# Softmax denominators of a block-tiled attention, gathered as rows of 64 queries and inverted there

## The chip, the core and the metric

One core of one Trainium2 chip runs the whole program in one launch. The metric is device time in microseconds (us) of that launch. TensorE is called PE (and PEld for its weight loads), VectorE DVE, ScalarE ACT, GpSimd POOL. SP is the engine that here only issues DMAs, each a transfer between DRAM and the on-chip memory or within it.

## What is computed

A "macaron" layer over 2 sequences of 2048 tokens with 256 features: half a mixture-of-experts feed-forward block, attention, and the same half block again. The change lies in the attention only:

```
paths = sigmoid(x @ Wp + bp)                      # 8 heads x 5 depths for each token
agree = pq * pk + (1 - pq) * (1 - pk)
sim   = cumprod(agree, -1).sum(-1) / 5            # a score for each query and key
sim   = where(mask, -inf, sim)                    # causal
attn  = softmax(sim, -1)
ctx   = attn @ V                                  # V = x @ Wv, 8 heads of 32
out   = ctx @ Wo
```

## The kernel before, in words

The attention runs in chunks of 512 queries: 4 chunks in each of the 2 sequences, n = 0 to 7 (c = n % 4). In a chunk there are two groups g of 4 heads, and in a group a step j for each tile of 128 keys up to the diagonal, 4(c+1) steps; over both sequences 160 steps, numbered q. A step makes the scores of 4 heads transposed (keys on partitions, queries along the row) on PE in two halves of 2 heads (`scores`, L1441; on the diagonal also a mask, L1445), their exponentials on ACT into a ring of tiles `probs` (L1550), and then on PE the product with V into the bank `cx` (`contexts`, L1462).

The denominator of a query is the sum of its exponentials over all keys. DVE adds the tiles of two neighbouring steps (a pair; L1723), and `ones` (L1473) multiplies each pair's sum by a 128x32 stationary of ones, 512 queries at a time: the bank `dn` then holds each head's denominator 32 times, on the 32 partitions of that head. Every such product of 32-bit numbers stands in the trace as two MATMUL and two LDWEIGHTS, and the four heads go to four column groups of the array that work side by side. PE's order around a pair is: first half of the scores of step q+1, `ones` of the pair that began three steps before, second half of the scores, `contexts` of step q.

When a group is done, ACT copies `dn` to `dd` (128x512, L1557), DVE inverts it in two halves of 256 (`recip`, L1695), and DVE multiplies the product with V by it into `heads` (`divide`, L1708); for the first chunk of a sequence `keep` (L1689) copies the product aside first. `output` (L1411) is the product with Wo.

What DVE does beside the pair sums is set by the table `PIECES`: for each chunk, after which pair sum which piece comes (`combine`, `stats`, `norm`, `read`, `mono`, `high`, `low`, `queries`, `keep`, `recip`, `divide`, `add`). `read` is the sum of a projected tile and a bias that frees the bank `misc` for PE. `mono`, `high`, `low` and `queries` make the features of the next chunk's keys and queries in `Kf` and `Qf`. SP turns these by DMA transposes into `KT` (L1301) and `QT` (L1308), 4 transfers each for a chunk, in `turn_features`; the first scores of a chunk wait for both. All DMAs of the attention are issued by SP, in program order, and a wait on SP holds everything behind it.

The feed-forward weight half `w1_first` is loaded once and used by both blocks; `moe` is a tile of its own through which the first block's rows come in.

Of the kernel before, what the change touches and what calls it, by code (L numbers as in the profile page):

```python
# [23 lines left out]
ALU = mybir.AluOpType  # L24
# [23 lines left out]
QC = SEQ // CH  # L48
MASKED = -30000.0
# [24 lines left out]
def macaron(nc, x, Wp, bp, Wv, Wo, nw, nb, wg, inter_w, inter_b, output_w, output_b,  # L74
# [6 lines left out]
    moe_rows = nc.dram_tensor("moe_rows", [TOKENS + CAP, D], F32).ap()  # L81

    with ExitStack() as top:
        def sb(name, shape, dt=F32):
# [7 lines left out]
            ones16=sb("ones16", [P, P], F16), ones32=sb("ones32", [P, DH]),  # L92
            minus_half=sb("minus_half", [P, 2 * TT]), act_idle=sb("act_idle", [P, 1]),
# [16 lines left out]
        first_ffn_and_attention(nc, mem, constant_args, ffn_args, (Wp, bp, Wv, Wo, moe_rows))  # L110
# [60 lines left out]
def constant_programs(nc, ctx, sems, mem, bank, made, wg, res_coef, nw, nb, inter_b, res_inter_b, res_inter_w,  # L171
# [27 lines left out]
    def gpsimd(pool):  # L199
# [6 lines left out]
        pool.memset(mem["ones32"][:], 1.0)  # L206

        pool.memset(mem["wgc"][:, :, NG:DH], 0.0)
        pool.memset(mem["minus_half"][:], -0.5)
        pool.wait_ge(filled, 5)  # L210
# [9 lines left out]
        pool.memset(mem["same_expert"][:, :, 0:1], 0.0)  # L220
        pool.iota(ids[:], pattern=[[P, NT]], base=TOKENS, channel_multiplier=1).then_inc(filled, 1)
        pool.iota(ranks[:], pattern=[[-1, NE]], base=NE, channel_multiplier=0).then_inc(filled, 1)
        pool.wait_ge(filled, 9)
# [176 lines left out]
def ffn_programs(nc, ctx, sems, mem, layer, x_tiles, x_in, res_w1, res_w2, res_b2, inter_w, output_w, output_b, slots_in,  # L400
# [526 lines left out]
    def scalar(act, beside=None):  # L927
# [35 lines left out]
        for i, (parts, raw) in enumerate(pieces):  # L963
            act.wait_ge(w_in[i], 16)
# [140 lines left out]
P_RING = 5  # L1105

TURNS = TT * 16

LATE_REST = 1920
# [11 lines left out]
def summed_pair(c, g, j):  # L1121

    return (c, g) != (QC - 1, NG2 - 1) or j < TT * c + 2

# [21 lines left out]
     2: [("read", 2, 2), ("read", 2, 3), ("keep", 0, 0)], 3: [("recip", 0, 0, 0), ("recip", 0, 0, 1), ("mono", 2)]},  # L1146
    {0: [("divide", 0, 0), ("keep", 0, 1), ("read", 3, 0), ("high", 2)], 1: [("read", 3, 1), ("low", 2)],
     2: [("read", 3, 2), ("queries", 2)], 3: [("read", 3, 3), ("recip", 0, 1, 0), ("recip", 0, 1, 1)],
     4: [("divide", 0, 1)], 5: [("recip", 1, 0, 0)], 6: [("add", 0, 0), ("recip", 1, 0, 1)],
     7: [("divide", 1, 0), ("add", 0, 1)]},  # L1150
    {1: [("recip", 1, 1, 0)], 2: [("recip", 1, 1, 1), ("divide", 1, 1)], 3: [("mono", 3)], 4: [("high", 3)],
     5: [("low", 3), ("queries", 3)], 6: [("add", 1, 0), ("combine", 4)], 7: [("add", 1, 1), ("recip", 2, 0, 0)],
     8: [("recip", 2, 0, 1)], 9: [("divide", 2, 0)], 10: [("stats", 4)], 11: [("norm", 4), ("combine", 5)]},
    {1: [("read", 4, 0), ("recip", 2, 1, 0)], 2: [("read", 4, 1), ("recip", 2, 1, 1)],
# [19 lines left out]
]  # L1174


def attention_programs(nc, ctx, sems, mem, ffn, Wp, bp, Wv, Wo, moe_rows):

# [66 lines left out]
    for q, (b, c, g, j) in enumerate(steps):  # L1247
        if not summed_pair(c, g, j):
            ones_at.setdefault((q, "behind"), q)
        elif j % 2 == 0:  # L1250
            ones_at.setdefault((q + 3, "between"), q)
# [531 lines left out]
```

## Time and profile before

| what | value |
|---|---|
| time, median of 3 runs | 1198.21 us (1197.65 to 1198.96) |
| the profiled execution | 1198.53 us, of it 1196.2 us from the first to the last instruction |
| PE busy | 1167.2 us (98%) |
| DVE busy | 882.7 us (74%) |
| ACT busy | 686.2 us (57%) |
| mean granted TensorE clock | 0.997 |

The profile is of one execution. Its rows give for each instruction a start and a duration; overlapping matmuls each carry their own latency, so the time that PE needs for a group is read from the start of one group to the start of the next, not from its busy time. An idle time in brackets stands ahead of the instruction that ended it, with what released it. Times in the views count from the first instruction; the attention proper (its steps) runs from about 409 to 800 us.

### The profile page before, as it was taken

The page shows a single profiled execution, that of the slowest core. Times are in us where ns is not written, and L with a number is a line of the kernel's source. Part 1 is how long each engine was busy: PE and PEld are TensorE (multiplying, and loading weights), DVE is VectorE, ACT ScalarE, POOL GpSimd, SP SyncE. Part 2 cuts the span into 40 slices and gives each one's busy share as a digit, 9 for nine tenths or more (in the row PEclk, how much of TensorE's full clock was granted, in tenths as well). Part 3 has the DMA queues.
Part 4 walks back from the last instruction along what each step waited for, and adds up shares of the span by engine and source line. Part 5 has one row for each costly group of instructions (what it writes and reads, how often), then busy time and mean ns, then how long its engine had stood idle before and what let it go on. Part 6 is the DMA issues. An engine that isn't in the chain of part 4 may idle for free. (4 is left out here: it accounts for less than half of the span.)

```text
span 1196.2 us, 29633 instructions
## 1 busy us (share of the span) xinstructions
PE 1167.2 (98%) x11741; PEld 866.6 (72%) x11741; DVE 882.7 (74%) x1927; ACT 686.2 (57%) x998; POOL 274.5 (23%) x322
## 2 busy tenths in 40 slices
PE   7999999999999999999999999979999999999998
PEld 6888899999989744434353443338888989898987
DVE  6867478888867886878779776667865459788774
ACT  5454455445444577787868778755554445544543
POOL 4651711121121000001100000015625501223422
PEclk9999999999999999999999999999999999999999
DMA  9702234444203563320554040016113415645522
GB/s 290 210 1 97 99 98 163 132 145 160 94 27 99 92 83 60 49 60 3 90 73 73 2 67 7 3 48 153 37 36 120 155 54 155 155 126 149 124 56 54
DMA packets 144996, 110.66 MB, mean 93 GB/s; under 512 B 73132, under 2 KB 132856, under 8 KB 144888
## 3 DMA queue, kind: packets, MB, share of 16 engines
q1 hardware_dynamic: 135672, 92.27, 29.5%
q0 software_dynamic: 9216, 16.85, 6.2%
q8 instruction: 79, 1.29, 0.5%
q14 instruction: 29, 0.24, 0.1%
HBM read 57.59 MB, written 34.73 MB: 77 GB/s over the span
## 5 line engine op out<-in xcount | busy, mean ns | idle before, releaser
L301 ACT ACTIVATE f_h<-f_up,vecT 128x512 f32<-128x512 f32 x256 | 176.5, 689 | 376.4 <-PE f_up L290 372.8
L1550 ACT ACTIVATE a_probs<-a_S 128x1024 f32<-128x1024 f32 (+3 forms) x320 | 273.1, 899 | 63.8 <-PE a_S L1445 31.4
L311 DVE TENSOR_TENSOR f_h_lo<-f_h,f_h_hi 128x512 fp32r<-128x512 f32 x256 | 176.1, 690 | 131.5 <-ACT f_h_hi L301 130.6
L1723 DVE TENSOR_TENSOR a_probs<-a_probs 128x2048 f32<-128x2048 f32 (+2 forms) x78 | 147.5, 1890 | 47.7 <-ACT a_probs L1550 43.7
L301 ACT ACTIVATE f_h_hi<-f_up,vecT 128x512 fp32r<-128x512 f32 x256 | 174.7, 682 | 0.0
L322 PE MATMUL f_down<-f_w_hi,f_h_hi 128*128 128x256 f32 x512 | 145.3, 284 | 0.7 <-DVE f_h_lo L311 0.7
L1462 PE MATMUL a_cx<-a_probs,a_V 128*32 128x512 f32 (+3 forms) x1280 | 144.9, 528 | 0.8 <-ACT a_probs L1550 0.6
L324 PE MATMUL f_down<-f_w_hi,f_h_lo 128*128 128x256 f32 x512 | 144.8, 283 | 0.0
L323 PE MATMUL f_down<-f_w_lo,f_h_hi 128*128 128x256 f32 x512 | 144.7, 283 | 0.0
L322 PE MATMUL f_down<-f_ew_hi,f_h_hi 128*128 128x256 f32 x512 | 143.4, 280 | 0.1
L323 PE MATMUL f_down<-f_ew_lo,f_h_hi 128*128 128x256 f32 x512 | 142.9, 279 | 0.0
L324 PE MATMUL f_down<-f_ew_hi,f_h_lo 128*128 128x256 f32 x512 | 142.6, 279 | 0.0
L1441 PE MATMUL a_S<-a_QT,a_early_keys 128*32 128x512 f16 (+3 forms) x1792 | 122.8, 358 | 4.8 <-ACT a_probs L1550 3.5
L1441 PEld LDWEIGHTS a_S<-a_QT,a_early_keys 128*32 128x32 f16 x1792 | 43.3, 96 | 90.0 <-ACT a_probs L1550 43.0
L322 PEld LDWEIGHTS f_down<-f_w_hi,f_h_hi 128*128 128x128 f32 x512 | 97.9, 191 | 5.5 <-DVE f_w_lo L773 1.5
L323 PEld LDWEIGHTS f_down<-f_w_lo,f_h_hi 128*128 128x128 f32 x512 | 97.7, 191 | 3.8
L322 PEld LDWEIGHTS f_down<-f_ew_hi,f_h_hi 128*128 128x128 f32 x512 | 96.3, 188 | 5.0 <-DVE f_h_lo L311 0.7
L323 PEld LDWEIGHTS f_down<-f_ew_lo,f_h_hi 128*128 128x128 f32 x512 | 96.1, 188 | 4.4
L324 PEld LDWEIGHTS f_down<-f_w_hi,f_h_lo 128*128 128x128 f32 x512 | 97.7, 191 | 0.0
L324 PEld LDWEIGHTS f_down<-f_ew_hi,f_h_lo 128*128 128x128 f32 x512 | 96.2, 188 | 0.0
L290 PE MATMUL f_up<-f_x_hi,f_w_hi 128*128 128x512 f32 x256 | 85.9, 417 | 6.1 <-DVE f_x_hi L273 5.1
L580 POOL DMA_INDIRECT slots_in<-f_y_all,f_scatter_at x64 | 66.8, 1044 | 73.9 <-issue 73.9
(189 smaller groups left out, 2120.2 us busy)
## 6 DMA issues: line engine op xcount, KB each, us to landing
f_aT_all<-in_L_ffn_inter_w SPq DMA_DIRECT2D x32, 512.0 KB, 3.6
f_aT_all<-in_L_ffn_output_w SPq DMA_DIRECT2D x32, 512.0 KB, 4.6
slots_in<-f_zeros SPq DMA_DIRECT2D x16, 516.0 KB, 12.6
f_aT_all<-slots_in SPq DMA_DIRECT2D x16, 516.0 KB, 4.6
out<-x_all SPq DMA_DIRECT2D x9, 512.0 KB, 3.3
x_all<-in_L_attn_x SPq DMA_DIRECT2D x8, 512.0 KB, 8.9
moe_rows<-f_zeros SPq DMA_DIRECT2D x8, 512.0 KB, 8.0
a_moe<-moe_rows SPq DMA_DIRECT2D x6, 512.0 KB, 4.1
```

What stands on the lines that cost most here:

```text
L290: last = nc.tensor.matmul(bank[:], w(kd), xs[:, kd, :], start=(n == 0), stop=(n == 3 * KD - 1))
L301: i = self.nc.scalar.activation(to, self.up_ps[k % UP_BANKS][:], ACT.Gelu_apprx_tanh, bias=bias)
L311: nc.vector.tensor_tensor(lo, h, hi, ALU.subtract).then_inc(self.h_split, 1)
L322: nc.tensor.matmul(bank, hi, w2_hi, start=(k == 0), stop=False)
L323: nc.tensor.matmul(bank, hi, w2_lo, start=False, stop=False)
L324: last = nc.tensor.matmul(bank, lo, w2_hi, start=False, stop=(k == NK - 1))
L580: nc.gpsimd.indirect_dma_start(out=slots_in, out_offset=bass.IndirectOffsetOnAxis(ap=scatter_at[:, t:t + 1], axis=0), in_=y_all[:, t, :], ...
L1441: last = nc.tensor.matmul(S[hp][k:k + DH, i, lo:CH], KT[j // TT][:, h, j % TT * P + k:j % TT * P + k + DH], QT[:, c % 2, h, lo:CH], start= ...
L1462: last = nc.tensor.matmul(cx[G % 2][i * DH:(i + 1) * DH, lo:CH], V[:, v_tile(b * QC, j), h * DH:(h + 1) * DH], probs[:, q % P_RING, i, lo: ...
L1550: nc.scalar.activation(probs[:, q % P_RING, hp * 2:hp * 2 + 2, lo:CH], S[hp][:, :, lo:CH], ACT.Exp).then_inc(exp_done[hp], 1)
L1723: v.tensor_tensor(total, total, probs[:, (q + 1) % P_RING, :, lo:CH], ALU.add).then_inc(s["summed"], 1)
```

## The change

For all groups but those of (c, g) = (3, 1), the denominators are gathered in compact form. `one_of` is a 128x15 tile of zeros with a column of ones in the middle; a slice of 8 columns of it has the ones in column k. For each pair sum `ones` now makes, for each block k of 64 queries and each head, a product of that 8-column stationary with 64 columns of `probs`: row k of the head's 8 rows in `dn` gathers the denominators of queries 64k to 64k+63. ACT copies 128x64 to `dnc`, DVE inverts 128x64 in one instruction, and SP writes it to DRAM (`rec_rows`), waits for that write, and reads each head's 8 rows back as one row of 512 onto the 32 partitions of that head in `dd`, in four DMAs. `divide` waits for those. The pair sums stay as they are. The ring `probs` has 6 tiles in place of 5, with another assignment; `moe` uses the room of `w1_first`, which is loaded again for the second block at the end of SP's attention program.

```diff
-probs = sb("probs", [P, P_RING, HG, CH])
+probs = sb("probs", [P, A_RING + B_RING, HG, CH])
-    moe = sb("moe", [P, TT, D])
+    moe = mem["w1_first"][:].rearrange("p k n -> p (k n)").rearrange("p (t d) -> p t d", d=D)
+    dnc = sb("dnc", [P, NG2, DW])
...
+            if G in compact_number:
+                for k in range(lo // DW, DB):
+                    for i in range(HG):
+                        last = nc.tensor.matmul(dn[i * DH:i * DH + DB, 0:DW], mem["one_of"][:, DB - 1 - k:2 * DB - 1 - k],
+                                                probs[:, slot[q], i, k * DW:(k + 1) * DW],
+                                                start=(first and k == 0), stop=(final and k == DB - 1))
...
+            if G in compact_number:
+                nc.scalar.copy(dnc[:, G % NG2, :], dn[:, 0:DW]).then_inc(s["dd_ready"], 1)
...
+            if half is None:
+                v.reciprocal(dnc[:, g, :], dnc[:, g, :]).then_inc(s["rec_ready"], 1)
+                return
...
+        def spread(n, g):
+            G = n * NG2 + g
+            sp.wait_ge(s["rec_ready"], compact_number[G] + 1)
+            sp.dma_start(rec_rows[g], dnc[:, g, :]).then_inc(s["rec_out"], 16)
+            sp.wait_ge(s["rec_out"], 16 * (compact_number[G] + 1))
+            if G >= NG2:
+                sp.wait_ge(s["divided"], G - NG2 + 1)
+            for i in range(HG):
+                row = rec_rows[g, i * DH:i * DH + DB, :].rearrange("b w -> (b w)")
+                sp.dma_start(dd[i * DH:(i + 1) * DH, g, :], whole(row, DH)).then_inc(s["spread"], 16)
...
+        for m in range(NS // 2):
+            for what, *args in pieces.get(m, ()):
+                if what == "combine" and 3 <= args[0] < NC - 1:
+                    load_moe(args[0] + 1)
+                elif what == "low":
+                    turn_keys(*args)
+                elif what == "queries":
+                    turn_queries(*args)
+                elif what == "recip" and len(args) == 2:
+                    spread(*args)
+        sp.wait_ge(s["combined"], NC)
+        sp.dma_start(mem["w1_first"][:], next_w1.rearrange("(k p) n -> p k n", p=P)[:, :, 0:INTER // 2]).then_inc(w1_in, 16)
...
-     6: [("add", 5, 1), ("low", 7)], 7: [("queries", 7)], 8: [("recip", 6, 0, 0)], 9: [("recip", 6, 0, 1)],
-     10: [("divide", 6, 0)]},
+     6: [("add", 5, 1), ("low", 7)], 7: [("recip", 6, 0), ("queries", 7)], 9: [("divide", 6, 0)]},
```

Three places in the order. The first is SP, from the turning of chunk 7's keys on (L1301 and L1320 turn keys, L1308 and L1330 turn queries). Before:

```order
L1301 DMA_TRANSPOSE a_late_keys<-a_Kf 128x8x128 [waits a_s_done1,a_s_done0,a_kf_ready]
L1301 DMA_TRANSPOSE a_late_keys<-a_Kf 128x8x128 [waits a_s_done1,a_s_done0] x3
L1308 DMA_TRANSPOSE a_QT<-a_Qf 128x8x128 [waits a_s_done1,a_s_done0,a_qf_ready]
L1308 DMA_TRANSPOSE a_QT<-a_Qf 128x8x128 x3
```

And the same place now:

```order
L1320 DMA_TRANSPOSE a_late_keys<-a_Kf 128x8x128 [waits a_s_done1,a_s_done0,a_kf_ready]
L1320 DMA_TRANSPOSE a_late_keys<-a_Kf 128x8x128 [waits a_s_done1,a_s_done0] x3
L1337 DMA rec_rows<-a_dnc 128x64 [waits a_rec_ready]
L1343 DMA a_dd<-rec_rows 32x512 [waits a_divided,a_rec_out]
L1343 DMA a_dd<-rec_rows 32x512 x3
L1330 DMA_TRANSPOSE a_QT<-a_Qf 128x8x128 [waits a_s_done1,a_s_done0,a_qf_ready]
L1330 DMA_TRANSPOSE a_QT<-a_Qf 128x8x128 x3
```

The write, the wait for it and the four reads of group (6, 0) now stand between the keys and the queries of chunk 7.

The second is DVE beside it, in chunk 6, from the sum ahead of `queries` of chunk 7 on (L1723 and L1781 are the pair sums). Before:

```order
L1723 TENSOR_TENSOR a_probs<-a_probs 128x2048 [waits a_pv_done,a_exp_done1,a_exp_done0]
L1679 COPY a_Qf<-a_Kf 128x32x64 [waits a_qT_done]
L1679 COPY a_Qf<-a_Kf 128x32x64
L1723 TENSOR_TENSOR a_probs<-a_probs 128x2048 [waits a_pv_done,a_exp_done1,a_exp_done0]
L1695 RECIPROCAL a_dd<-a_dd 128x256 [waits a_dd_ready]
L1723 TENSOR_TENSOR a_probs<-a_probs 128x2048 [waits a_pv_done,a_exp_done1,a_exp_done0]
L1695 RECIPROCAL a_dd<-a_dd 128x256 [waits a_dd_ready]
L1723 TENSOR_TENSOR a_probs<-a_probs 128x4x384 [waits a_pv_done,a_exp_done1,a_exp_done0]
L1708 TENSOR_TENSOR a_heads<-a_cx,a_dd 128x512 [waits a_wo_done,a_pv_done,a_norm_chain]
```

And now:

```order
L1781 TENSOR_TENSOR a_probs<-a_probs 128x2048 [waits a_pv_done,a_exp_done1,a_exp_done0]
L1744 RECIPROCAL a_dnc<-a_dnc 128x64 [waits a_dd_ready]
L1728 COPY a_Qf<-a_Kf 128x32x64 [waits a_qT_done]
L1728 COPY a_Qf<-a_Kf 128x32x64
L1781 TENSOR_TENSOR a_probs<-a_probs 128x2048 [waits a_pv_done,a_exp_done1,a_exp_done0] x2
L1763 TENSOR_TENSOR a_heads<-a_cx,a_dd 128x512 [waits a_wo_done,a_pv_done,a_spread]
L1781 TENSOR_TENSOR a_probs<-a_probs 128x4x384 [waits a_pv_done,a_exp_done1,a_exp_done0]
```

Two inversions of 256 columns, each behind a pair sum of its own, are one of 64 ahead of the queries' copies; the division waits for DMAs (`a_spread`) and stands one pair sum earlier.

The third is PE at the first step of a chunk, around `ones` (L1473 and L1514). Before:

```order
L1441 MATMUL a_S<-a_QT,a_early_keys 32x512 [waits a_exp_done0,a_qT_done,a_kT_done]
L1441 MATMUL a_S<-a_QT,a_early_keys 32x512 x7
L1473 MATMUL a_dn<-a_probs,ones 32x512 [waits a_dd_ready,a_summed]
L1473 MATMUL a_dn<-a_probs,ones 32x512 x3
L1441 MATMUL a_S<-a_QT,a_early_keys 32x512 [waits a_exp_done1]
```

And now:

```order
L1479 MATMUL a_S<-a_QT,a_early_keys 32x512 [waits a_exp_done0,a_qT_done,a_kT_done]
L1479 MATMUL a_S<-a_QT,a_early_keys 32x512 x7
L1514 MATMUL a_dn<-a_probs,one_of 8x64 [waits a_dd_ready,a_summed]
L1514 MATMUL a_dn<-a_probs,one_of 8x64 x31
L1479 MATMUL a_S<-a_QT,a_early_keys 32x512 [waits a_exp_done1]
```

Four products of 512 columns are 32 of 64; the place in PE's order is the same.

## Rows read from the trace of the kernel before

**Rows 1.** Groups of instructions, attention, by form (busy us, mean ns).

```profile
L1550 ACT ACTIVATE a_probs<-a_S 128x1024 f32<-128x1024 f32 x224 | 219.4, 1029 | 37.1 <-PE a_S L1441 29.6 <-PE a_S L1445 6.5
L1723 DVE TENSOR_TENSOR a_probs<-a_probs 128x2048 f32<-128x2048 f32 x48 | 109.9, 2289 | 36.3 <-ACT a_probs L1550 35.4
L1695 DVE RECIPROCAL a_dd<-a_dd 128x256 f32<-128x256 f32 x32 | 55.3, 1738 | 2.1 <-ACT a_dd L1557 2.1
L1557 ACT COPY a_dd<-a_dn 128x512 f32<-128x512 f32 x16 | 9.5, 596 | 1.8 <-PE a_dn L1473 1.8
```

**Rows 2.** Timeline of PE over one pair of steps in chunk 6.

```profile
704.42 0.60 PE L1441 MATMUL a_S<-a_QT,a_early_keys 128*32 128x512 f16 x8
704.85 1.03 PE L1462 MATMUL a_cx<-a_probs,a_V 128*32 128x512 f32 x8
...
707.88 1.03 PE L1473 MATMUL a_dn<-a_probs,ones 128*32 128x512 f32 x8
708.74 0.60 PE L1441 MATMUL a_S<-a_QT,a_early_keys 128*32 128x512 f16 x8
```

**Rows 3.** Timeline of PE, diagonal steps and chunk change: the smallest matmuls.

```profile
756.00 0.23 PE L1445 MATMUL a_S<-mask,id 128*32 128x128 f16 x4
...
756.33 0.23 PE L1445 MATMUL a_S<-mask,id 128*32 128x128 f16 x4
756.39 0.60 PE L1462 MATMUL a_cx<-a_probs,a_V 128*32 128x256 f32 x8
...
758.56 0.39 PE L1462 MATMUL a_cx<-a_probs,a_V 128*32 128x128 f32 x8
758.78 0.60 PE L1441 MATMUL a_S<-a_QT,a_early_keys 128*32 128x512 f16 x8
```

**Rows 4.** Busy time and counts by stretch: PE, PEld, DVE, ACT, POOL; clock; DMA.

```profile
750.32:756.39 6.07, 6.07 (x157) 3.37 (x153) 2.64 (x3) 2.71 (x5) 0.00 (x0) 1.00 0.02 4
...
795.50:798.90 3.40, 3.40 (x39) 2.17 (x32) 2.00 (x3) 0.00 (x0) 0.00 (x0) 0.50 0.00 0
...
707.00:717.00 10.00, 10.00 (x172) 3.79 (x168) 9.70 (x8) 8.78 (x11) 0.00 (x0) 1.00 1.13 175
```

**Rows 5.** Timeline of SP's DMA issues, chunk 7's keys and queries.

```profile
705.35 6.27 SPq L1301 DMA_TRANSPOSE a_late_keys<-a_Kf  x4
711.73 5.40 SPq L1308 DMA_TRANSPOSE a_QT<-a_Qf  x4
```

**Rows 6.** Timeline of PE at chunk 7's first step.

```profile
720.08 0.61 PE L1441 MATMUL a_S<-a_QT,a_early_keys 128*32 128x512 f16 x8 [0.52 <-DMA a_QT<-a_Qf]
```

**Rows 7.** DMA issues, KB each, median us from issue to landing.

```profile
a_moe<-moe_rows SPq DMA_DIRECT2D x6, 512.0 KB, 4.1
...
out<-y SPq DMA_DIRECT2D x2, 256.0 KB, 2.1
```

**Rows 8.** Timeline of SP: how long a plain issue takes.

```profile
363.07 0.47 SPq L1289 DMA_DIRECT2D a_bpb<-in_L_attn_bp  x1
...
367.15 0.36 SPq L1282 DMA_DIRECT2D a_moe<-moe_rows  x1
```

**Rows 9.** Timeline of DVE and PE around 440 us.

```profile
438.42 0.68 DVE L1708 TENSOR_TENSOR a_heads<-a_kept,a_dd 128x512 f32<-128x512 f32 x1
...
440.19 1.21 PE L1371 MATMUL a_misc<-a_wvp,a_yT 128*32 128x296 f32 x16 [0.66 <-DVE a_z L1648]
```

**Rows 10.** Timeline of ACT, DVE and PE around 640 us.

```profile
636.27 1.03 ACT L1550 ACTIVATE a_probs<-a_S 128x1024 f32<-128x1024 f32 x1 [0.45 <-PE a_S L1445]
...
637.79 2.29 DVE L1723 TENSOR_TENSOR a_probs<-a_probs 128x2048 f32<-128x2048 f32 x1
...
640.13 1.06 PE L1473 MATMUL a_dn<-a_probs,ones 128*32 128x512 f32 x8 [0.97 <-DVE a_probs L1723]
```

**Rows 11.** Timeline of DVE and PE around 490 us.

```profile
487.68 0.69 DVE L1708 TENSOR_TENSOR a_heads<-a_cx,a_dd 128x512 f32<-128x512 f32 x1
...
495.58 1.06 PE L1473 MATMUL a_dn<-a_probs,ones 128*32 128x512 f32 x8 [0.28 <-DVE a_probs L1723]
```

**Rows 12.** Timeline of DVE and PE, chunk 6's last pairs and the attention's end.

```profile
714.93 1.75 DVE L1695 RECIPROCAL a_dd<-a_dd 128x256 f32<-128x256 f32 x1
...
795.10 3.29 PE L1411 MATMUL a_misc<-a_wo,a_heads 128*32 128x256 f32 x32 [3.05 <-DVE a_heads L1708]
```

**Rows 13.** Timeline of PE: a chunk's second step waits for ACT.

```profile
759.86 0.62 PE L1441 MATMUL a_S<-a_QT,a_early_keys 128*32 128x512 f16 x8 [0.48 <-ACT a_probs L1550]
```

More of the change, by code:

```diff
@@ L1123, in summed_pair, with compact @@
     return (c, g) != (QC - 1, NG2 - 1) or j < TT * c + 2
+def compact(c, g):
+    return (c, g) != (QC - 1, NG2 - 1)
 BESIDE = [
@@ L1256, in attention_programs @@
         ones_of_group.setdefault(group_of(q), []).append(q)
-    pairs = [q for q, (b, c, g, j) in enumerate(steps) if j % 2 == 0 and summed_pair(c, g, j)]
-    pair_number = {q: i for i, q in enumerate(pairs)}
+    base_of = {q: q - j % 2 for q, (b, c, g, j) in enumerate(steps) if summed_pair(c, g, j)}
+    adds = [q for q in range(NS) if base_of.get(q, q) != q]
+    add_number = {q: i for i, q in enumerate(adds)}
+    last_add = {base_of[q]: i for i, q in enumerate(adds)}
+    slot, before_in_slot, last_in_slot = [], [], {}
+    for q, (b, c, g, j) in enumerate(steps):
+        quad = sum(1 for p in steps[:q + 1] if p[3] % TT == 0) - 1
+        at = quad % A_RING if j % TT == 0 else A_RING + (quad * (TT - 1) + j % TT - 1) % B_RING
+        slot.append(at)
+        before_in_slot.append(last_in_slot.get(at))
+        last_in_slot[at] = q
+    compact_number = {G: i for i, G in enumerate(G for G in range(NC * NG2) if compact(G // NG2 % QC, G % NG2))}
     def v_tile(n, t):
@@ L1467, in ones @@
             G, lo = group_of(q), lo_of(q)
-            if q in pair_number:
-                pe.wait_ge(s["summed"], pair_number[q] + 1)
-            if q == ones_of_group[G][0] and G:
+            first, final = q == ones_of_group[G][0], q == ones_of_group[G][-1]
+            if q in last_add:
+                pe.wait_ge(s["summed"], last_add[q] + 1)
+            if first and G:
                 pe.wait_ge(s["dd_ready"], G)
-            for i in range(HG):
-                last = nc.tensor.matmul(dn[i * DH:(i + 1) * DH, lo:CH], mem["ones32"][:], probs[:, q % P_RING, i, lo:CH],
-                                        start=(q == ones_of_group[G][0]), stop=(q == ones_of_group[G][-1]))
+            if G in compact_number:
[4 more added lines that the diff above has]
+                                                start=(first and k == 0), stop=(final and k == DB - 1))
+            else:
+                for i in range(HG):
+                    last = nc.tensor.matmul(dn[i * DH:(i + 1) * DH, lo:CH], mem["ones32"][:],
+                                            probs[:, slot[q], i, lo:CH], start=first, stop=final)
             last.then_inc(s["den_done"], 1)
```

126 lines of the change are left out of this document (66 added, 60 removed).

## The prediction

> **What bounds the kernel now.** I read the counts and means by form for the attention first, then one pair of steps in the timeline, then the places where PE sat idle. By sums DVE and ACT look heavy: two steps cost ACT four exponentials of 1.03 us, 4.1 us, and DVE a pair sum of 2.29 us beside its table of pieces [rows 1]. PE sets the pace all the same. In the steady part a pair of steps takes it 708.74 - 704.42 = 4.32 us from start to start, and there is no idle time in it [rows 2]; ACT waits for PE's scores in that pace (the 37 us ahead of the exponentials, nearly all of it ended by PE) and DVE for ACT's exponentials (36 us) [rows 1]. So what DVE or ACT gains is worth nothing unless PE stood waiting for it, and what PE or a wait of PE gets longer by is paid in full.
>
> **DVE and ACT, removed.** 28 of the 32 inversions of 256 columns go, 28 x 1.738 = 48.7 us of DVE [rows 1]; 14 of 64 columns come. At a quarter of the columns I take 0.45 us each, 6 us (between nothing and the old 1.74 each, 24 us), so DVE is freed of about 42 us. ACT's 14 copies shrink from 596 ns; at a third of that it gains 5 us. Where PE waited for DVE behind those instructions there are two places. At 440 us a `read` came behind a division and a `keep`, and PE waited 0.66 us for it [rows 9]; both now come a pair later and `read` goes first: -0.7. At 640 us PE waited 0.97 us for a pair sum that began at 637.79, right behind inversion, division and `keep`; its exponentials were there at 636.27 + 1.03 = 637.3 [rows 10], so it can begin 0.5 us sooner: -0.5. In the other direction, at 490 us the division of (1, 1), 0.69 us, moves from ahead of a pair sum to ahead of the feature chain that already made PE wait [rows 11]: +0.5 (0 to 0.7). These three leave -0.7.
>
> **PE, changed.** A full pair's denominators are 8 MATMUL in 0.86 us today (707.88 to 708.74) [rows 2]. Now they are 64, in 16 sets of four that work side by side. No row shows a product of 64 columns of 32-bit numbers. The nearest in array work are the 128-column products of 16-bit numbers, since a 32-bit column takes twice a 16-bit one's time (512 columns in 0.43 us for four of the first, 0.22 of the second): their seven sets of four from 756.00 to 756.39 take 0.056 us each [rows 3]. 16 x 0.056 = 0.89 us, +0.03 for a full pair, half that for a pair that begins in the middle of the diagonal. With 50 full and 14 half pairs in compact form: 50 x 0.03 + 14 x 0.015 = +1.7 us. The lower bound is nothing, the columns streamed being the same. The upper bound is the smallest 32-bit row, 128 columns in (758.78 - 758.56) / 2 = 0.11 us a set [rows 3]: were 64 columns no cheaper, a pair would take 1.76 us, and the whole +0.9 x 57 = +51 us. I take the low one, because sets at 0.056 us stand in the trace and 32-bit times halve with the columns. PE also has to be fed 112 matmuls in a pair's 4.35 us, 39 ns each; it took 157 in 6.07 us without a gap, 39 ns each [rows 4].
>
> The Trainium skill, TensorE: Matmul & The Clock Gate, part 1, states that start-to-start of matmuls never drops below about 25 ns however small they are. The rows disagree for four column groups side by side: 28 matmuls in 0.39 us are 14 ns each [rows 3]. By the rule 64 matmuls would take 1.6 us, +0.74 a pair; by the rows 0.9.
>
> **SP, added.** Every compact group now costs SP a write, a wait for it, and four reads, and whatever stands behind on SP waits. The chain from inversion to division has two pair times, 8.7 us, nearly everywhere. Alone it needs: the write at least 2.1 us, the shortest landing in the trace [rows 7], 2.3 with issue and wake-up; four issues of 0.36 to 0.47 us, 1.8 [rows 8]; the landing of the last another 2.1: some 6 us. It fits where no transposes are queued ahead. Behind them it is later by what is left of them; in (0, 1) and (2, 0) the reads land about when DVE comes to the division, so 0 there, with up to 1 us each in the range.
>
> The place where it does not fit is (6, 0). Its write now stands between the keys and the queries of chunk 7. Before, SP issued the keys until 711.6 and the queries from 711.73 to 717.1 [rows 5], and chunk 7's first scores began at 720.08 after a wait for just those queries [rows 6]: no slack is left there. The DMA engines are full throughout (share 1.13) [rows 4]. Now SP comes to the write at 711.6 with the last keys still under way, so it is done at 713.9; the four issues end at 715.7; the queries are issued from 715.7 to 721.1, and the scores begin 2.95 us after, as now: 724.05. That is +4.0 us of PE's time (3.5 if the write takes 2.1 and an issue 0.36; 6.5 if the write takes a loaded 4.1 [rows 7] and an issue 0.6). DVE comes to the division of (6, 0) at about 715, where an inversion starts today [rows 12], and waits for the reads until 715.7 + 2.1 = 718, with two pair sums behind it; PE wants those only around the chunk's first steps and stands still then anyway, so I add nothing.
>
> PE then idles about 4.5 us. After its idle time of 3.05 us near the end [rows 12] the granted clock was 0.50, the 1.2 GHz level, for 3.4 us [rows 4]. I expect the same here: 3.4 us at half the clock lose 1.7 (0 if it is not lowered). The loads of other chunks' queries have many microseconds to spare; the reload of `w1_first` is issued about 25 us before the second block, and the two small fills at the start weigh 0.1 at most, which I leave out.
>
> **Sum.** -0.7 + 1.7 + 4.0 + 1.7 = +6.7 us. The profiled execution took 1198.53 us, so 1205.2; its median counterpart is 1198.21, 0.3 lower: 1204.9 us.
>
> **The rivals.**
> - *The wait for the queries is hidden or short.* If SP slipped the write under the running transposes and the engines caught up, the queries would land within 1 us of today's, and the clock would stay: -0.7 + 1.7 + 1 = +2, 1200.2. For it: the engines, not SP, limit the transposes, and the write is small. Against: SP waits for the write's landing before it issues anything else. 0.16.
> - *Faster, by ACT's and DVE's relief.* At the start of most chunks PE waits 0.48 us for an exponential, the last of five such waits being that of chunk 7's second group [rows 13]; if the freed ACT and DVE cured these, 5 x 0.48 = 2.4 us, with the gains of 0.7 and 0.5 above 3.6, and the queries did not bind at all, the sum is -3.6 + 1.7 = -1.9, and a feeding of PE at no cost makes it -3.6: 1194.6. Against: ACT's copy stands behind those exponentials, not ahead. It decides only if the queries come less than 1 us later. 0.07.
> - *A floor under each matmul, whatever its columns.* At the 27 ns that a 128-column 32-bit matmul takes in its set of four (0.11 / 4) [rows 3] the price is the +51 us above: 1256. Against: the rows at 14 ns, a stretch of 28 only; a pair now has 64 in a row. 0.07. The floor named above from the Trainium skill (TensorE: Matmul & The Clock Gate, part 1) is this mechanism, and by its 25 ns it would be 0.74 x 50 + 0.37 x 14 = +42 us.
> - *Divisions held by the spread at many groups.* Each 1 to 1.5 us late of 14 would hold pair sums, which have 0.4 to 0.7 us of slack before PE wants them (a sum ended at 640.08, PE took it at 640.13 [rows 10]): 5 more microseconds, 1210. For it: transposes are queued ahead of six of them. 0.12.
> - *My forecast*, 1201.5 to 1208: 0.58.
>
> **How the numbers follow.** A measurement of this kernel tells about 0.2%, 2.4 us, from no change. Faster by more: 0.07 and a little of the first, 0.08. Within: the first rival, 0.16. Slower: the rest, 0.76. The range leaves out the dear matmuls and half the faster case: 1197.5 to 1212.
>
> **What would show it.** `ones` from start to start 0.89 us for a full pair; PE's first scores of chunk 7 near 724 with a wait of about 4.5 us put down to the DMA of the queries; 0.50 of granted clock in the 3 to 4 us behind it; no wait at 440; DVE's busy time about 42 us lower. It is wrong if a set of four takes more than 0.06 us, or the scores of chunk 7 begin before 722.

## The result, and the profile after

The changed kernel took 1207.95 us in the median of four runs (1207.19 to 1209.56), the kernel before 1198.24 beside it: ratio 1.0083, 95% interval 1.0069 to 1.0097, so 9.7 us slower. The profiled execution took 1207.55 us with a span of 1205.8 (1198.53 and 1196.2 before). The page's counts, after:

```profile
span 1205.8 us, 35978 instructions
PE 1171.4 (97%) x14877; PEld 906.9 (75%) x14877; DVE 843.4 (70%) x1913; ACT 682.3 (57%) x998; POOL 274.0 (23%) x324
...
q8 instruction: 103, 1.69, 0.6%
```

The last row is a DMA queue: its packets, their MB, and the share of the DMA engines' time that they took. Before, the page had 29,633 instructions and 79 packets on this queue named "instruction"; 24 more packets for 6,345 more instructions, each of 16 KB. The groups that answer to [rows 1], attention only:

```profile
L1596 ACT ACTIVATE a_probs<-a_S 128x1024 f32<-128x1024 f32 x224 | 219.3, 1025 | 49.4 <-PE a_S L1479 39.9 <-PE a_S L1483 7.4 <-DVE a_probs L1781 0.3
L1781 DVE TENSOR_TENSOR a_probs<-a_probs 128x2048 f32<-128x2048 f32 x48 | 110.0, 2291 | 71.9 <-ACT a_probs L1596 71.7
L1514 PE MATMUL a_dn<-a_probs,one_of 128*8 128x64 f32 x3648 | 63.9, 221 | 0.8 <-DVE a_probs L1781 0.5 <-issue 0.2
L1744 DVE RECIPROCAL a_dnc<-a_dnc 128x64 f32<-128x64 f32 x14 | 7.6, 545 | 0.0
```

DVE has 39 us less to do, and nearly all of it became idle time: ahead of its pair sums it waited 36 us before [rows 1] and 72 now. One full pair's denominators lie between their start and the next scores, as in [rows 2]:

```profile
663.01 0.61 PE L1479 MATMUL a_S<-a_QT,a_early_keys 128*32 128x512 f16 x8 [0.76 <-DMA a_QT<-a_Qf]
663.44 1.08 PE L1514 MATMUL a_dn<-a_probs,one_of 128*8 128x64 f32 x64
664.33 0.40 PE L1479 MATMUL a_S<-a_QT,a_early_keys 128*32 128x512 f16 x4
```

664.33 - 663.44 = 0.89 us, the predicted price. The first row ends a wait that the prediction doesn't price: chunk 6's queries come late as well. SP's queue at chunk 7, beside [rows 5]:

```profile
708.26 6.32 SPq L1320 DMA_TRANSPOSE a_late_keys<-a_Kf  x4
714.63 0.57 SPq L1337 DMA_DIRECT2D rec_rows<-a_dnc  x1
717.97 1.70 SPq L1343 DMA_DIRECT2D a_dd<-rec_rows  x4
719.78 6.19 SPq L1330 DMA_TRANSPOSE a_QT<-a_Qf  x4
```

The round trip from the write's issue to the first read took 3.34 us behind the transposes, and the queries' turn 6.19 us instead of 5.40. PE and DVE at the same place, beside [rows 6]:

```profile
722.61 0.24 PE L1483 MATMUL a_S<-mask,id 128*32 128x128 f16 x3 [0.54 <-issue]
...
722.67 0.69 DVE L1763 TENSOR_TENSOR a_heads<-a_cx,a_dd 128x512 f32<-128x512 f32 x1 [4.67 <-DMA a_dd<-rec_rows]
...
727.87 1.05 PE L1479 MATMUL a_S<-a_QT,a_early_keys 128*32 128x512 f16 x8 [4.46 <-issue]
```

The gap of 4.46 us is put down to issue, but the work on both sides of it is the same wait for the queries as in [rows 6]: their last transpose was issued by 725.97 and landed at 727.78 (raw records), 0.09 us before the scores started. Behind the gap, windows with the columns of [rows 4]:

```profile
724.00:727.80 3.80, 0.00 (x0) 0.00 (x0) 1.63 (x2) 0.00 (x0) 0.00 (x0) 1.00 0.87 163
727.80:731.20 3.40, 3.33 (x80) 2.45 (x84) 0.00 (x0) 1.02 (x1) 0.00 (x0) 0.50 0.02 5
```

The clock fell to the 1.2 GHz level for 3.4 us, as forecast. To see where the time goes, I took the start of each step's `contexts` in both traces; the lag of after behind before changes at these steps (worked out from the two timelines; steps are numbered through the attention, chunk 7 begins with 128):

```
step                          lag     change  what stands there
start                        +0.21    +0.21
  7 (chunk 1's first scores) +1.04    +0.82   queries late
 11                          +0.21    -0.82   the wait of [rows 9] is gone
 35                          +0.90    +0.28   the pair sum of [rows 11]
 43, 47                      +1.93    +0.92   PE stops inside a sequence, twice
 93                          +1.24    -1.13   the wait of [rows 10] is gone
103, 104 (chunk 6)           +2.70    +1.23   queries late; division (5, 0) late
126                          +3.80    +0.74   PE stops inside a sequence
127 (chunk 7's first scores) +9.41    +5.61   queries late, then the half clock
140                          +9.46
```

The steps left out add 1.6 us in small amounts, of 0.03 a pair in most places. A stop of PE moves a step by more than the idle time in brackets, which leaves out the modelled end of the matmul before it: at 518.05 the brackets have 0.26 us, and from start to start the two matmuls are 0.63 us apart where the same two took 0.21 before.

### The profile page after: what moved, and what is told of

Read it like the earlier page. It is cut to its first block and busy times, and to the rows that moved or that the text cites. A ratio compares the mean times of both kernels' runs of the same rounds, so it can differ in the third digit from the quotient of the medians.

```text
span 1205.8 us, 35978 instructions
## 1 busy us (share of the span) xinstructions
PE 1171.4 (97%) x14877; PEld 906.9 (75%) x14877; DVE 843.4 (70%) x1913; ACT 682.3 (57%) x998; POOL 274.0 (23%) x324
## 3 DMA queue, kind: packets, MB, share of 16 engines
q0 software_dynamic: 9216, 16.85, 6.1%
## 5 line engine op out<-in xcount | busy, mean ns | idle before, releaser
L1781 DVE TENSOR_TENSOR a_probs<-a_probs 128x2048 f32<-128x2048 f32 (+2 forms) x78 | 147.6, 1893 | 79.9 <-ACT a_probs L1596 77.5
```

The source lines that it names most:

```text
L1781: v.tensor_tensor(total, total, probs[:, slot[q], :, lo:CH], ALU.add).then_inc(s["summed"], 1)
```

## The experiments

Two theories stood after this. By the first, the loss is SP's queue: the spread holds back the turns of queries. By the second, it is also TensorE's supply: 6,272 more instructions (3,136 MATMUL and as many LDWEIGHTS) have to be fetched, in packets that run on the DMA engines. Each run below was timed beside runs of the kernel before on the same chip.

**Split sums alone.** The kernel before, its sums in blocks of 64 columns, old stationary:

```diff
-            for i in range(HG):
-                last = nc.tensor.matmul(dn[..., lo:CH], mem["ones32"][:], probs[:, q % P_RING, i, lo:CH], ...)
+            parts = [(lo, CH)] if <last group> else [(at, at + 64) for at in range(lo, CH, 64)]
+            for a, z in parts:
+                for i in range(HG):
+                    last = nc.tensor.matmul(dn[..., a:z], mem["ones32"][:], probs[:, q % P_RING, i, a:z], ...)
```

> The kernel before with one thing of the change: each set of matmuls of `ones` is cut into blocks of 64 columns (8 blocks of 4 in a full pair), with the old stationary of 32 columns of ones, so the denominators, reciprocals and queues are the old ones. It holds all of the added TensorE instructions and none of the spread. Theory that the added instructions cost only their own issue time, as the prediction had it (0.03 us per full pair): 1198.2 + 1.7 = 1199.9. Theory that they also have to be fetched, by the DMA engines that carry the transposes: TensorE stops within sequences (about 0.25 to 0.5 us each, four or five times) and the turns of keys and queries get longer, so 1202 to 1203.5. Theory that the whole loss is the spread's: 1198.2.

Measured: 1202.31 us, ratio 1.0033 (1.0021 to 1.0045), about +4 (2.5 to 5.4). The trace is of the slowest of its six runs, 1205.47 us. With no spread in it, it has PE's stops at two of the same three places (steps 43 and 126; a third is at 452.79), and chunk 6's queries late by as much as in the changed kernel (+0.85 at step 103):

```profile
518.53 0.24 PE L1445 MATMUL a_S<-mask,id 128*32 128x128 f16 x4 [0.25 <-issue]
...
723.82 0.23 PE L1445 MATMUL a_S<-mask,id 128*32 128x128 f16 x3 [0.61 <-issue]
725.40 0.61 PE L1441 MATMUL a_S<-a_QT,a_early_keys 128*32 128x512 f16 x8 [0.79 <-issue]
```

So by the median the added instructions cost more than twice what their issue costs (1.7 us by the prediction), and chunk 6's wait is theirs, not the spread's.

**No spread.** The changed kernel without it; the divisions multiply by ones:

```diff
-                elif what == "recip" and len(args) == 2:
-                    spread(*args)
...
+        nc.gpsimd.memset(dd[:], 1.0).then_inc(s["spread"], 1)
...
-                dve.wait_ge(s["spread"], 16 * HG * (compact_number[G] + 1))
+                dve.wait_ge(s["spread"], 1)
+                dve.wait_ge(s["rec_ready"], compact_number[G] + 1)
```

> The changed kernel without the five DMAs of each spread and without SP's wait between them: the divisions multiply by a tile of ones (so the heads are not normalised; the reciprocals of the compact rows are still computed, and not used). Theory that SP's queue is what loses: the late queries of chunks 6 and 7, the held division and the half clock go, together 6.8 us, so 1201.1. Rival, that the added fetches make the turns of the queries long whatever SP waits for: at least half of the gap before chunk 7's first scores stays (over 2 us), so 1204 or more.

Measured: 1202.91 us, ratio 1.0036 (1.0023 to 1.0049). That is between the two forecasts: the long gap of chunk 7 is gone (0.40 us at 723.52) but 1.8 us more stays than the first theory allows. The queries' turn ran from 714.14 to 721.46, 7.3 us. The DMA page of the windows of that turn, before (5.4 us) and in this run (7.3 us), each row in 40 slices:

```profile
GB/s 11 9 248 290 292 169 289 294 265 112 210 220 194 214 203 220 181 184 153 145 218 223 214 207 218 199 186 164 146 179 225 210 205 194 205 209 195 190 194 175
...
q8 instruction: 1, 0.02, 1.3%
```

```profile
GB/s 219 217 209 205 203 179 216 159 196 196 119 7 0 0 7 10 8 10 172 291 269 268 250 221 219 167 197 137 217 212 291 208 159 32 0 0 0 7 8 10
...
q8 instruction: 2, 0.03, 2.3%
```

In the second the transposes all but stand still for seven slices of 0.185 us, 1.3 us, from 0.8 us after the start of an instruction packet at 715.29, and again from 0.6 us after the one at 719.72. The turn of chunk 7's queries over the runs, with the packets that start inside it: 5.40 us with none before its last 0.1 us (before), 5.89 and 6.19 with one (spread only, after), 7.00, 7.32, 7.47 and 7.81 with two (GpSimd's queue, no spread, swap, split sums). The raw records of all 14 traces hold 224 such turns of keys or queries. Counted by the packets that start in a turn, but for its last 0.3 us: the 28 with none, nor one in the 0.3 us ahead, took 5.35 to 5.53 us; those with one took 6.3 in the median (5.6 to 8.6, of which chunk 4's keys 7.3 to 7.9), and the twelve with two 7.1 (5.9 to 7.8). So one packet more is some 0.8 us more in the median, and not the only thing that makes a turn long.

**The spread in GpSimd's queue.**

```diff
 (SP's list)
-                elif what == "recip" and len(args) == 2:
-                    spread(*args)
 (GpSimd's list, `spread` with pool. for sp.)
                 elif what == "low":
                     one_again(*args)
+                elif what == "recip" and len(args) == 2:
+                    spread(*args)
```

> The changed kernel with the spread moved from SP's queue to GpSimd's, which has next to nothing to do in the attention: the same five DMAs and the same wait, but no transposes queued behind them. Theory that what costs is SP's in-order hold: 1201 to 1202, and the queries of chunk 7 land before they are asked for. Rival, that the traffic and the latency of the spread cost, wherever it is issued (the divisions wait, the transposes share engines with it): 1205 or more.

Measured: 1204.06 us, ratio 1.0043 (1.0030 to 1.0056), between the two forecasts. The page counts GpSimd's DMAs on another queue, "software_dynamic" (11,456 packets against 9,216 in the changed kernel), so this run changes the kind of queue as well as the place. The queries come nearly in time (a wait of 0.31 us at 726.02), but PE's stop ahead of it has grown to 1.71 us:

```profile
724.92 0.24 PE L1483 MATMUL a_S<-mask,id 128*32 128x128 f16 x3 [1.71 <-issue]
726.02 0.61 PE L1479 MATMUL a_S<-a_QT,a_early_keys 128*32 128x512 f16 x8 [0.31 <-issue]
```

**PE kept busy in the gap.**

```diff
+            if hp == 0 and q == start_of(NC - 1):
+                pe.wait_ge(exp_done[0], q)
+                for k in range(80):
+                    nc.tensor.matmul(S[0][:, 0, 0:P], mem["id16"][:], mem["mask16"][:], start=True, stop=True)
```

> The changed kernel with 80 more matmuls of 128 f16 columns into the free half of S ahead of the wait for chunk 7's queries, so that TensorE is busy through the gap that the late queries leave there; their results are overwritten. Theory that the half clock behind the gap costs 1.7 us of its own: the granted clock stays at full speed there and the time is 1206.2. Rival, that the loss there is the wait alone: 1207.9.

Measured: 1207.96 us, no gain. The trace says why, and still gives the clock's price:

```profile
723.90:728.70 4.80, 4.80 (x87) 4.47 (x80) 2.59 (x3) 0.22 (x1) 0.00 (x0) 1.00 1.17 157
730.10:731.90 1.80, 1.77 (x81) 1.42 (x85) 0.00 (x0) 1.02 (x1) 0.00 (x0) 1.00 0.04 9
```

At the full clock the first scores (730.13) and the step's `contexts` (731.89) are 1.76 us apart; in the changed kernel 731.21 - 727.87 = 3.34. The half clock cost 1.58 us. But the queries landed 2.3 us later than in the changed kernel; their turn, 7.29 us, began 1.2 us later and was 1.1 us longer, with one packet inside it and one that started 0.13 us ahead of it. I read that as another effect of instructions to fetch (160 more); this run alone doesn't prove it, and 0.7 us of the 2.3 were there at step 126, ahead of the added matmuls.

**Queries of chunk 7 ahead of the spread.** In SP's loop over the list of pieces:

```diff
-            for what, *args in pieces.get(m, ()):
+            row = sorted(pieces.get(m, ()), key=lambda w: w == ("recip", 6, 0))
+            for what, *args in row:
```

> The changed kernel with one swap in SP's queue: the turn of chunk 7's queries stands ahead of the spread of (6, 0), so its transposes no longer wait for that round trip; nothing else differs. Theory that SP's order alone makes the loss at chunk 7: the gap of 4.5 us there and the half clock behind it go (5.6 us), chunk 6's wait and the added instructions stay: 1202.5 to 1203.5. Rival, that the spread of (6, 0), now behind four transposes, makes its division some 4 us later and DVE's sums, which stand behind it, then hold TensorE: 1205 or more.

Measured: 1212.66 us, ratio 1.0124 (1.0109 to 1.0140), the slowest of all; the rival holds, and it costs more than that asked for. The wait was not cured but moved, from the queries to the division, and from there to the pair sums behind it:

```profile
727.99 0.69 DVE L1764 TENSOR_TENSOR a_heads<-a_cx,a_dd 128x512 f32<-128x512 f32 x1 [10.97 <-DMA a_dd<-rec_rows]
```

```profile
723.14 0.62 PE L1480 MATMUL a_S<-a_QT,a_early_keys 128*32 128x512 f16 x8 [0.99 <-issue]
730.40 1.90 PE L1515 MATMUL a_dn<-a_probs,one_of 128*8 128x64 f32 x64 [6.65 <-DVE a_probs L1782]
```

**64 more matmuls ahead of the attention.**

```diff
+            for k in range(64):
+                nc.tensor.matmul(S[0][k % 4 * DH:k % 4 * DH + DH, 0, 0:DH], mem["id16"][:, 0:DH], mem["mask16"][:, 0:DH],
+                                 start=True, stop=True)
             scores(0, 0)
```

> The changed kernel with 64 small matmuls (32 columns each) more ahead of the attention's first scores; they take about 1 us, and their results are overwritten. Counted from the attention's first scores, TensorE stops without a wait in the middle of a sequence at its matmul number 3098 (525.67 us, in a set of one-column sums) and at number 7901 (722.61 us, between small matmuls of the last steps of chunk 6), and at the same two numbers in each of the variants of the changed kernel run so far, whose times differ by up to 2 us. Theory that TensorE runs out of fetched instructions there, at the edge of a fetched block: the stops move by 64 matmuls, to 3034 and 7837. Rival, that something in the data or in the program's waits at these places stops it: they stay at 3098 and 7901. The time by either: 1207.5 to 1210.

Measured: 1209.20 us (1206.22 to 1211.39). Neither number: there is no stop of PE at 3098 or 7901, nor at 3034 or 7837. The stops went elsewhere (471.58, 1.25 us, and 495.85, 0.36 us). That a program's place stops PE by itself is refuted; that the stop lies at the edge of a block moved by 64 is not shown either. What holds over all runs is the time: each stop of PE inside a sequence ends 2.2 to 3.0 us after an instruction packet of 16 KB has started. Seven such stops, taken from the raw records:

```
run                    PE resumes at   packet began at   later by
changed kernel            518.05          515.55           2.50
changed kernel            525.67          523.45           2.22
changed kernel            722.61          720.42           2.20
split sums alone          518.53          516.19           2.34
no spread                 722.33          719.72           2.61
spread in GpSimd's queue  724.92          722.46           2.46
64 more ahead             471.58          469.27           2.31
```

In all 14 traces PE stops 20 times inside a sequence of the attention for over 0.2 us without a wait, and all 20 stops end 2.20 to 3.00 us after a packet has started. Such moments make up only 15% of the attention's time, so this isn't chance. What the stops don't need is load on the DMA engines: from the packet's start to PE's, their busy share was 0.02 to 0.25 for 13 of the 20 (those of steps 43 and 47 among them, 0.09 and 0.02; the stop of 1.25 us at 471.58 has 0.13) and 0.5 to 1.34 for the other seven. What all 20 have is dense work: 318 or more MATMUL and LDWEIGHTS records in the 5 us before the stop. The kernel before never has more than 283 in 5 us, and neither it nor its variants with whole sums have such a stop. Dense work alone isn't enough either: such stretches make up 17% of the attention in the changed kernel with its queries turned first (further down), which has no stop of this size.

**Four blocks of 128, spread in GpSimd's queue.**

```diff
-DB = 8
+DB = 4
```

> The variant with the spread in GpSimd's queue (1204.06 us), with 4 blocks of 128 queries in place of 8 of 64: 16 matmuls for the sums of a full pair in place of 32. Theory that the number of TensorE instructions, by their fetches and their issue, makes the 4 us that the split sums alone cost: 12 of 28 added matmuls for a full pair remain, so about 2.3 us are given back, 1201.5 to 1202.3. Rival, that the time goes by columns and by the spread: 1204.

Measured: 1201.76 us, ratio 1.0031 (1.0019 to 1.0043), against 1204.06: 2.3 us given back, as expected. (The two ratios' intervals overlap; a second pair of runs, below, points the same way.) In its trace PE has no stop inside a sequence from 430 us on, the packets between 410 and 805 us are 61 against 76 (51 before), and PE has at most 339 instructions in 5 us against 447. Most of what is left is a wait of 4.35 us at 724.24 for chunk 7's queries, whose turn took 8.64 us with the four reads of the spread (713.26 to 715.23) and a packet inside it.

**The kernel before, reordered on DVE.**

```diff
-    {0: [("divide", 0, 0), ("keep", 0, 1), ("read", 3, 0), ("high", 2)], 1: [("read", 3, 1), ("low", 2)],
+    {0: [("read", 3, 0), ("high", 2)], 1: [("divide", 0, 0), ("keep", 0, 1), ("read", 3, 1), ("low", 2)],
...
-    {0: [("recip", 4, 0, 1), ("divide", 4, 0), ("keep", 4, 1)], 1: [("high", 6)], 2: [("low", 6)],
+    {0: [("recip", 4, 0, 1), ("high", 6)], 1: [("divide", 4, 0), ("keep", 4, 1)], 2: [("low", 6)],
```

> The kernel before with two pieces of the change's order on DVE and nothing else: read(3, 0) and the high parts of chunk 2 ahead of divide(0, 0) and keep(0, 1), which come a pair later, and the same for (4, 0) with the high parts of chunk 6. Theory that this order takes away the two waits at 440 and 640 us (0.82 and 1.13 us less in the changed kernel): 1198.2 - 1.9 = 1196.3. Rival, that the shorter reciprocals and copies took them away and the order alone does not: 1198.2.

Measured: 1196.86 us, ratio 0.9987 (0.9978 to 0.9996), near the first forecast. Both waits go (-0.86 at step 11, -0.97 at step 93); at step 99 a pair sum that is now behind gives 0.62 back, and chunk 7's first scores another 0.43. What the changed kernel gained, it gained by order and not by cheaper reciprocals.

**Queries ahead of keys, kernel before.** This keeps the order on DVE of the run before it. The queries are turned ahead of the keys for chunks 1 to 7 on SP, and on PE:

```diff
             if hp == 0 and q == start_of(b * QC + c):
-                pe.wait_ge(s["kT_done"], (b * QC + c + 1) * TURNS)
                 pe.wait_ge(s["qT_done"], (b * QC + c + 1) * TURNS)
+            if hp == 0 and g == 0 and j == TT * c:
+                pe.wait_ge(s["kT_done"], (b * QC + c + 1) * TURNS)
```

> The kernel before with the reordering on DVE of the last call (1196.86 us), and with the turn of each chunk's queries ahead of that of its keys in SP's queue (chunks 1 to 7); TensorE waits for the queries at the chunk's first scores and for its keys only at the first of its diagonal tiles. Theory that the waits of the first scores of chunks 1 and 7 (0.9 us each at 429.96 and 719.26) are for queries alone, which are the last to be turned: both go, 1196.9 - 1.8 = 1195.1. Rival, that the keys or the feature copies on DVE, which wait for the turns, become late in their stead: 1196.9 or more.

Measured: 1195.77 us, ratio 0.9982 (0.9973 to 0.9991): 2.4 us below the kernel before and 1.1 below the run before it (the two ratios' intervals overlap). Chunk 7's first scores start at 718.17 without a wait, 1.91 us ahead of [rows 6], 1.3 of which it already led by at step 120.

**The same in the changed kernel**, with the spread of (6, 0) between chunk 7's queries and keys. PE's waits as above, chunk 1's queries ahead of its keys too, and:

```diff
 (pieces of chunk 6)
-7: [("recip", 6, 0), ("queries", 7)]
+7: [("queries", 7), ("recip", 6, 0)]
 (SP)
-                elif what == "low":
-                    turn_keys(*args)
                 elif what == "queries":
                     turn_queries(*args)
                 elif what == "recip" and len(args) == 2:
                     spread(*args)
+            for what, *args in pieces.get(m, ()):
+                if what == "queries":
+                    turn_keys(*args)
```

> The changed kernel with the same: queries turned ahead of keys, TensorE's wait for the keys at the first diagonal tile; the spread of (6, 0) stands between the turn of chunk 7's queries and that of its keys, so neither the queries wait for the spread nor the spread for eight transposes, as it did for four more of them in the swap run before. All 8 blocks of 64 and all spreads stay. Theory that the loss of the spread is a loss of order in SP's queue: the waits of chunks 1, 6 and 7 (0.8, 0.9, 3.9 us) and the half clock (1.6) go, and what the added instructions cost stays: 1207.95 - 7.2 = 1200.8. Rival, that DVE's hold at the division of (6, 0) takes its place: 1204 or more.

Measured: 1206.04 us, ratio 1.0075 (1.0062 to 1.0088). The rival came out. The queries are in time everywhere, and now divisions of four groups wait for their reads, up to 6.2 us, with PE behind them; at 668.97 it is PE itself:

```profile
663.26 3.03 SPq L1343 DMA_DIRECT2D a_dd<-rec_rows  x4
...
668.13 0.69 DVE L1766 TENSOR_TENSOR a_heads<-a_cx,a_dd 128x512 f32<-128x512 f32 x1 [4.81 <-DMA a_dd<-rec_rows]
...
668.97 1.06 PE L1503 MATMUL a_cx<-a_probs,a_V 128*32 128x512 f32 x8 [1.84 <-DVE a_heads L1766]
```

**The same with four blocks**, `DB = 4` once more.

> The same with 4 blocks of 128 queries in place of 8 of 64, so 12 of the 28 added matmuls of a full pair. Eight blocks to four was worth 2.3 us with the spread in GpSimd's queue: 1198.5. By the theory that instructions and order are all that the change costs, this is the best that compact rows can do, and still above the kernel before with the same order (the run above it): 3 us more. Rival, that the relief of DVE and ScalarE shows once the waits are gone: at or below that run.

Measured: 1204.07 us, ratio 1.0050 (1.0037 to 1.0063): 5.6 us above the forecast, since the divisions wait here too (6.9 us at 724.95). The step from eight to four blocks is 2.0 us here (single runs scatter by 4 to 5 us), and the whole is 8.3 us above the kernel before with the same order, where the forecast had 3.

**The spread alone.** The kernel before with this on SP, at the 14 places of the change:

```diff
+        def spread(n, g):
+            k = order.index((n, g))
+            sp.wait_ge(s["dd_ready"], n * NG2 + g + 1)
+            ...
+            sp.dma_start(rec_rows[k % 2], mem["id32"][:, 0:64]).then_inc(s["rec_out"], 16)
+            sp.wait_ge(s["rec_out"], 16 * (k + 1))
+            for i in range(HG):
+                row = rec_rows[k % 2, i * DH:i * DH + 8, :].rearrange("b w -> (b w)")
+                sp.dma_start(late_rest[i * DH:(i + 1) * DH, k % 2 * CH:(k % 2 + 1) * CH], whole(row, DH))...
```

> The kernel before with the spread's DMAs and nothing else of the change: at the same places of SP's queue 14 times a write of 128x64 to DRAM, the wait for it and four reads of 64 KB each into a scratch tile; they wait for ScalarE's copy of the denominators, no division waits for them, and what they carry is not used. With the split sums alone (1202.3) it makes the other half of the change. Theory that the two halves add up, with the spread worth what its absence gave back (5.0 us): 1203.4. The prediction's own terms for it (4.0 and 1.7): 1204.1. Rival, that the spread costs only where the added fetches have made the turns of the queries long: under 1201.

Measured: 1201.63 us, ratio 1.0039 (1.0026 to 1.0052), 3.5 by the medians. The trace lies on that of the kernel before to 0.02 us at every step from 11 to 126, and then:

```profile
711.50 0.53 SPq L1322 DMA_DIRECT2D rec_rows<-id  x1
713.59 1.70 SPq L1326 DMA_DIRECT2D a_late_rest<-rec_rows  x4
715.40 5.89 SPq L1312 DMA_TRANSPOSE a_QT<-a_Qf  x4
```

```profile
723.36 0.64 PE L1482 MATMUL a_S<-a_QT,a_early_keys 128*32 128x512 f16 x8 [3.80 <-DMA a_QT<-a_Qf]
```

One spread of fourteen costs all of it: 723.36 - 720.08 = 3.28 us of wait and 1.2 us of half clock behind it, +4.5 in the trace at step 127 (3.7 at the end of the program). Both forecasts were some 2 us high. The chunk's wait is 0.7 us and the half clock 0.5 us less than the prediction had them; the divisions that wait in the full change are not in this kernel.

## Why the prediction came out as it did

The median lies at the upper edge of the 1201.5 to 1208 of the likeliest case, 3.05 us above the number. The mechanism at chunk 7 was right; what fell short is the term for the added instructions, by a mechanism that it left out. In the profiled run the 9.46 us at step 140 are: chunk 7 5.61 (5.7 forecast), the small amounts 1.6 (1.7 forecast for the sums), and, in no term of the sum, 1.66 at PE's three stops, 1.23 at chunk 6 (0.4 of it from the late division of (5, 0)), 0.82 at chunk 1 and 0.21 at the start; the order gives -1.67 in place of -0.7. So some luck is in it too: the terms left out were partly paid by an order that gained more than forecast.

- *PE sets the pace, relief elsewhere is worth nothing.* Right: 39 us fewer on DVE (42 forecast) went into its idle time. But for the two waits that the order cured, no step up to 140 gained more than 0.1 us.
- *-0.7 at 440, -0.5 at 640, +0.5 at 490.* Measured -0.82, -1.13, +0.28: together -1.7, not -0.7. The 640 term was under-sized because I moved the pair sum by the exponential's end only, and the whole wait went. The -0.82 stands against the +0.82 at chunk 1: in the split sums alone, which keep the old order, the wait of [rows 9] took up 0.63 of the 0.68 that chunk 1 was late.
- *Ones, +1.7.* The step that failed. Its arithmetic holds: 0.89 us for a full pair, 14 ns for a matmul, and no floor of 25 ns as the Trainium skill (TensorE: Matmul & The Clock Gate, part 1) has it. But "PE also has to be fed" was judged from a stretch of 157 matmuls with the DMA share at 0.02 [rows 4], by what such a stretch can issue and not by what can be brought in behind it. In the changed kernel PE stops behind packets of instructions (1.7 us at steps 43, 47 and 126), and transposes stand still behind each packet, so that queries come late. That PE runs out of instructions there is my reading of the times and the dense work; no record shows PE asking for a packet. The split sums alone measured +4.0, and 16 of the 28 added matmuls of a pair taken away gave 2.0 and 2.3 us back in two pairs of runs. The Trainium skill (Trainium Architecture — The Big Picture, The software stack) says that instructions are 64 bytes and are brought into each engine's memory by DMA when the program is loaded. In the first this case agrees, 16 KB being 256 of them and 6,345 / 24 = 264 to a packet; but the packets run during the program.
- *"The loads of other chunks' queries have many microseconds to spare."* Wrong for chunk 6, which waited 0.76 us at 663.01, and for chunk 1 in the profiled run. I had followed SP's queue only at (6, 0). The cause at chunk 6 is the added instructions and not the spread: it is there with the split sums alone and not with the spread alone.
- *Chunk 7, +4.0 and +1.7.* Right in kind: 5.61 measured for 5.7. The half clock measured 1.58 against the run that kept PE busy. Within the 4.0, the write's round trip was sized at 2.3 us and took 3.3, and the queries' turn was taken as 5.4 and took 6.2. The wait that would show it was put down to issue and not to the DMA of the queries, though it is that wait. The scores began at 727.87 and not near 724, because all of it lies 3.8 us later by what came before: SP reached the write at 714.6 and not 711.6. The Trainium skill (DMA: Bandwidth & Descriptors, Anatomy of one DMA) has about 2.0 us as the fixed part of a DMA by the software path; on SP's queue, from issue to the first read after it, I find 1.5 us with nearly idle engines (643.90 to 645.38, share 0.09), and behind transposes 2.1 with the spread alone and 3.3 in the changed kernel.
- *Divisions held, priced nothing at (6, 0), 0.12 as a rival.* They waited 14.4 us in four places, and only the one of (5, 0) reached PE, 0.4 us. But it is the wall behind the first one: each of the three runs of the changed kernel that took the queries' wait away by SP's order met it.

By halves: split sums +3.8 by the medians and +4.0 by the ratio, spread +3.5 and +4.7, together 7.3 to 8.7; the order cures take 1.5 off. The whole is +9.7. So 2.5 to 3.9 us belong to neither half alone, and each of the two runs is known only to some 1.5 us either way. By the medians some 2 us of it have nothing to do with the spread: the kernel without the spread measured +4.4 where split sums and order make +2.3. It holds what no run has alone, the ring of six tiles and the room of `moe`; yet in the traces, where the split sums' is of a slow one of its runs, this part about adds up: by step 140 the kernel without the spread lags 4.1 us, and the split sums 5.8, from which the changes by order take 1.7. The other 1.8 us come with the spread (9.7 - 4.4 = 5.3 against 3.5 alone). Candidates for them are the longer turns under the spread's hold and the divisions' waits, which neither half has; how it splits stays open. The reload of `w1_first` is no candidate: the changed kernel's lag grows by 0.2 us from step 140 to the end. Also open is what exactly ties a stop to a block of instructions, since the forecast places of the run with 64 more matmuls failed.

## What to carry to other kernels

Before cutting matmuls into smaller ones, count instructions, not only columns: each 256 of them are another 16 KB packet on the DMA engines. Where transposes run that somebody waits for, a packet holds them up for about a microsecond; and where small matmuls stood dense, PE itself stopped at times, with the DMA engines idle or not. A DMA whose completion an in-order queue waits for costs its whole round trip to what stands behind it; list what that is at the tightest place, and where moving it helps one consumer, look for the next one (here the division, and the sums behind it). And when a change that frees an engine gains something, run the order without the change: here that alone, with the queries turned ahead of keys, gave 1195.77 us, the best version found.

## What was not expected of the hardware

- A DMA queue of instructions runs through the whole program: 79 packets of 16 KB before, 103 after. PE's stops inside a sequence without any wait end 2.2 to 3.0 us after such a packet starts. Their idle time was 0.21 to 1.25 us at a DMA share of 0.25 or less, and 0.29 to 1.71 us above it, the longest with the spread's reads beside the transposes.
- A turn of four transposes takes 5.4 us without an instruction packet inside it, 6.3 in the median with one and 7.1 with two; behind the two packets looked at above the engines moved next to nothing for 1.3 us.
- Most variants with more instructions scatter more: the kernel before stayed between 1197.62 and 1199.10 in eleven runs, the split sums between 1200.67 and 1205.47 in six, the four-block run on SP between 1201.57 and 1207.02 in six. It isn't a rule: without the spread five runs stayed between 1201.94 and 1203.07, with all the instructions in it.
